# Cross attention with one PSUM bank per row tile, and a projection on turned tiles

**Trace summary.** One profiled execution on the slowest core, in us unless ns is written; L12 is line 12 of the kernel. 1 busy time (PEld: TensorE's weight loads), 2 busy tenths in 40 slices (PEclk: granted clock), 3 DMA queues, 4 the chain that ended last, 5 costly groups with the idle time before them and its releaser, 6 DMA issues. The chain is left out here.

```text
span 2263.7 us, 28383 instructions
## 1 busy us (share of the span) xinstructions
PE 1908.2 (84%) x11706; PEld 991.1 (44%) x11706; DVE 1149.8 (51%) x1358; ACT 913.3 (40%) x1200; POOL 75.2 (3%) x88
## 2 busy tenths in 40 slices
PE   6999997654696588899999999999999998994734
PEld 3344443334464222244454444443544444652522
DVE  4755661634011233355545564554754547874467
ACT  1144446012110211145555455552655545652524
POOL 5000000000102000000000000000000000000000
PEclk9799998776798799999999999999999999997856
DMA  5303221202342200000000000000000000000010
GB/s 158 92 10 97 82 87 56 61 14 80 111 146 88 68 19 28 19 10 20 10 19 10 19 10 20 10 19 10 19 10 19 10 10 1 1 1 14 1 38 19
DMA packets 41937, 86.04 MB, mean 38 GB/s; under 512 B 7192, under 2 KB 26267, under 8 KB 40396
## 3 DMA queue, kind: packets, MB, share of 16 engines
q1 hardware_dynamic: 38828, 64.26, 9.3%
q0 software_dynamic: 2976, 19.93, 2.5%
HBM read 66.74 MB, written 12.06 MB: 35 GB/s over the span
## 5 line engine op out<-in xcount | busy, mean ns | idle before, releaser
L1909 DVE TENSOR_TENSOR a_acc<-a_acc,a_slot 128x1024 f32<-128x1024 f32 x216 | 261.3, 1220 | 351.7 <-ACT a_slot L1824 351.6
L1847 DVE TENSOR_REDUCE a_best_c<-a_duo 128x2 f32<-128x1024 f32 x256 | 300.8, 1218 | 185.8 <-PE a_duo L1679 185.8
L1679 PE MATMUL a_duo<-a_keys,a_query 64*128 64x512 f32 x1024 | 245.1, 598 | 32.0 <-ACT a_value L1786 21.7
L1689 PE MATMUL a_duo<-a_query,a_keys 64*128 64x256 f32 x2048 | 256.0, 389 | 6.1 <-DVE a_duo L1900 5.2
L1833 ACT ACTIVATE a_duo<-a_shift 128x1024 f32<-128x1024 f32 x202 | 207.9, 1029 | 126.1 <-DVE a_best_c L1847 118.0
L1824 ACT ACTIVATE a_slot<-a_duo 128x1024 f32<-128x1024 f32 x224 | 217.1, 1021 | 71.2 <-PE a_duo L1689 71.2
L1651 PE MATMUL a_duo<-a_ctxT,a_wk 128*64 128x512 f32 x1024 | 242.0, 596 | 1.1 <-PEq L1493 1.1
L1656 PE MATMUL a_duo<-a_wv,a_ctxT 128*64 128x512 f32 x1024 | 240.4, 592 | 0.0
L1689 PEld LDWEIGHTS a_duo<-a_query,a_keys 64*128 64x128 f32 x2048 | 187.2, 186 | 109.3 <-issue 83.5
L1703 PE MATMUL a_out<-a_slot,a_value 128*64 128x256 f32 x1792 | 218.7, 386 | 5.3 <-ACT a_slot L1824 5.3
L1441 DVE TENSOR_REDUCE b_best<-b_duo 128x2 f32<-128x1024 f32 x128 | 151.3, 1221 | 126.0 <-PE b_duo L1268 125.6
(11 more groups left out here) (342 smaller groups left out, 1698.6 us busy)
## 6 DMA issues: line engine op xcount, KB each, us to landing
a_ctxT<-ctx_t_in SPq DMA_DIRECT2D x32, 512.0 KB, 3.2
b_lead<-ctx_in POOLq DMA_DIRECT2D x8, 1536.0 KB, 7.0
e_win<-L_ffn_W_in_in SPq DMA_DIRECT2D x8, 1024.0 KB, 6.4
b_ctxT<-ctx_t_in SPq DMA_DIRECT2D x8, 512.0 KB, 6.2
b_kp<-b_ku SPq DMA_DIRECT2D x64, 64.0 KB, 2.5
e_wout<-L_ffn_W_out_in SPq DMA_DIRECT2D x8, 512.0 KB, 7.0
b_lead<-mask_1x1xSxS_fk_in POOLq DMA_DIRECT2D x2, 1536.0 KB, 7.5
inputs<-r_zero SPq DMA_DIRECT2D x1, 2560.0 KB, 7.5
```

The lines of the kernel that those rows point to most:

```text
L1679: mm = pe.matmul(item_duo(t, q)[:, o * CH:(o + 1) * CH], query[rows, g, b * S + q * P:b * S + (q + 1) * P], keys[rows, g, ch * CH:(ch + 1) ...
L1689: mm = pe.matmul(set_duo(turn(b, k), at)[:, o * 512 + i * S:o * 512 + (i + 1) * S], keys[rows, g, k * P:(k + 1) * P], query[rows, g, b * S ...
L1847: dve.tensor_reduce(best_c[:, ch, first + q:first + q + 5:4], item_duo(t, q)[:].rearrange("p (o n) -> p o n", o=2), AX.X, ALU.max).then_in ...
L1909: dve.tensor_tensor(acc[:, at, :], acc[:, at, :], probabilities(b, k, at), ALU.add).then_inc(summed, 1)
```

**Starting point.**

| what | before |
|---|---|
| median time | 2261.36 us |
| profiled execution: its time, its span | 2265.31 us, 2263.7 us |
| first set to last of the first cross attention's copies | 98.95 to 384.21 us |
| projection: first DMA issue to end of last addition | 397.62 to 453.31 us |
| L1441, VectorE's maximum of one bank pair (1024 columns) | 128 x 1221 ns |
| L1363, ScalarE's exponential of one bank pair | 128 x 1021 ns |
| granted clock, 200 to 300 us / 400 to 480 us | 1.00 / 0.71 |
| TensorE busy, 200 to 300 us / 400 to 480 us | 95.89 / 44.62 us |

**Computes.**

```python
qh = _split_heads(q @ wq + bq)          # 16 heads of 16
kh = _split_heads(k @ wk + bk)
vh = _split_heads(v @ wv + bv)
logits = jnp.einsum('bhqd,bhkd->bhqk', qh, kh) * inv_sqrt_dk
logits = logits + mask * -1000000000.0
attn = jax.nn.softmax(logits, axis=-1)
out = jnp.einsum('bhqk,bhkd->bhqd', attn, vh)
out = out.transpose(0, 2, 1, 3).reshape(q.shape[0], -1, D_MODEL)
return out @ wo + bo
```

**Modification.** Each quad and each set becomes four items, one for each row tile, with a PSUM bank of its own out of six in turn; the maxima and the exponentials take 512 columns at a time. In a slot TensorE issues sets 0, 1, 2 and quad 3, then the use of the slot before, then set 3 and quads 0, 1, 2. The projection loads the attention's output by batch, turns each tile of 128 rows so that rows stand on partitions, inverts 16 sums for each row there, scales, turns the tile back and multiplies it by two dense blocks of the output weight; the bias of the values goes through the weight once.

```diff
--- before.py
+++ after.py
-def project_heads(c, H, o_rows, sum_rows, b_v, w_o, b_o, x_from, x, ones, tag):
+def project_heads(c, o_rows, b_v, w_o, b_o, x_from, x, ident, ones, tag):
...
+            sp.dma_start(o[:, 0, :], o_rows.ap()[0]).then_inc(o_in[0], 16)
+            sp.dma_start(wo[:], w_o.rearrange("(k p) n -> p k n", p=P)).then_inc(w_in, 16)
+            sp.dma_start(bv[:], b_v.rearrange("(k p) -> p k", p=P), allow_slow_non_contiguous=True).then_inc(b_in, 16)
+            sp.dma_start(bo[:], b_o.rearrange("(a n) -> a n", a=1)).then_inc(b_in, 16)
+            sp.dma_start(o[:, 1, :], o_rows.ap()[1]).then_inc(o_in[1], 16)
             sp.dma_start(x[:], x_from.rearrange("(t p) d -> p t d", p=P)).then_inc(x_in, 16)
-
-        @block.gpsimd
-        def _(pool):
-            if small:
-                pool.memset(wo[:], 0.0).then_inc(cleared, 1)
-                pool.memset(bv[:], 0.0).then_inc(cleared, 1)
-
-                pool.memset(pick[:], 0.0).then_inc(cleared, 1)
-                pool.wait_ge(cleared, 3)
-                view = pick[:].rearrange("k (j d) -> k j d", j=4)
-                pool.affine_select(out=view, in_=view, compare_op=ALU.not_equal, fill=1.0, base=-16,
-                                   pattern=[[-32, 4], [0, 32]], channel_multiplier=1).then_inc(chosen, 1)
+            for b in range(2, B):
+                sp.dma_start(o[:, b, :], o_rows.ap()[b]).then_inc(o_in[b], 16)
...
         @block.tensor
         def _(pe):
-            if small:
-                pe.wait_ge(o_in, 16)
-                pe.wait_ge(chosen, 1)
-                for i in range(2 * B):
-                    pe.matmul(ps[i][:], pick[:], o[:, i // 2, i % 2 * 512:i % 2 * 512 + 512],
-                              start=True, stop=True).then_inc(spread, 1)
-            pe.wait_ge(w_in, 16 * NW)
-            for t in range(NT):
-                pe.wait_ge(normed, 2 * (t // QT) + 2)
-                if small:
-                    pe.wait_ge(inverted, 2 * t + 2)
+            def turn(t):
+                if t % QT == 0:
+                    pe.wait_ge(o_in[t // QT], 16)
                 for g in range(4):
                     at = g * S + t % QT * P
-                    pe.matmul(ps[t][:, 0:D], on[:, t // QT, at:at + P], wo[:, g, :], start=g == 0, stop=False)
-                pe.matmul(ps[t][:, 0:D], ones[0:1, :], bo[:], start=False, stop=True).then_inc(projected, 1)
+                    mm = pe.transpose(ps[t][:, g * P:(g + 1) * P], o[:, t // QT, at:at + P], ident[:])
+                mm.then_inc(turned, 1)
+            def turn_back(t):
+                pe.wait_ge(scaled, t + 1)
+                for k in range(KT):
+                    mm = pe.transpose(ps[t][:, k * P:(k + 1) * P], on[:, t, k * P:(k + 1) * P], ident[:])
+                mm.then_inc(back, 1)
+            def project(t):
+                pe.wait_ge(dense, t + 1)
+                for k in range(KT):
+                    pe.matmul(ps[t][:, D:2 * D], onT[:, t, k, :], wo[:, k, :], start=k == 0, stop=False)
+                pe.matmul(ps[t][:, D:2 * D], ones[0:1, :], bsum[:], start=False, stop=True).then_inc(projected, 1)
+            turn(0)
+            turn(1)
+            pe.wait_ge(w_in, 16)
+            pe.wait_ge(b_in, 32)
+            for k in range(KT):
+                mm = pe.matmul(ps[NT - 1][0:1, 0:D], bv[:, k:k + 1], wo[:, k, :], start=k == 0, stop=k == KT - 1)
+            mm.then_inc(biased, 1)
+            for t in range(NT):
+                turn_back(t)
+                if t + 2 == NT - 1:
+                    pe.wait_ge(bias_made, 1)
+                if t + 2 < NT:
+                    turn(t + 2)
+                if t == 0:
+                    pe.wait_ge(bias_made, 1)
+                project(t)
+        @block.scalar
+        def _(act):
+            for t in range(NT):
+                act.wait_ge(back, t + 1)
+                act.activation(onT[:, t], ps[t][:, 0:D].rearrange("p (k n) -> p k n", k=KT), ACT.Copy).then_inc(dense, 1)
 
         @block.vector
         def _(dve):
-            dve.wait_ge(o_in, 16 if small else 32)
-            dve.wait_ge(w_in, 16 * NW)
-            for i in range(2 * B):
-                cols = slice(i % 2 * 512, i % 2 * 512 + 512)
-                if small:
-                    dve.wait_ge(spread, i + 1)
-                    dve.reciprocal(inv[:, i // 2, cols], ps[i][:]).then_inc(inverted, 1)
-                    dve.wait_ge(inverted, 2 * i + 1)
-                    dve.tensor_tensor(inv[:, i // 2, cols], inv[:, i // 2, cols], o[:, i // 2, cols],
-                                      ALU.mult).then_inc(inverted, 1)
-                    dve.wait_ge(inverted, 2 * i + 2)
-                    for g in range(i % 2 * 2, i % 2 * 2 + 2):
-                        ins = dve.tensor_scalar(on[:, i // 2, g * S:(g + 1) * S], inv[:, i // 2, g * S:(g + 1) * S],
-                                                bv[:, g:g + 1], None, ALU.add)
-                    ins.then_inc(normed, 1)
-                else:
-                    dve.tensor_tensor(on[:, i // 2, cols], sums[:, i // 2, cols], o[:, i // 2, cols],
-                                      ALU.mult).then_inc(normed, 1)
-            dve.wait_ge(x_in, 16)
-            for t in range(NT):
+            def scale(t):
+                dve.wait_ge(turned, t + 1)
+                heads = ps[t][:].rearrange("p (h r) -> p h r", h=H)
+                dve.reciprocal(inv[:, t, :], heads[:, :, dh]).then_inc(inverted, 1)
+                dve.wait_ge(inverted, t + 1)
+                dve.tensor_tensor(on[:, t, :].rearrange("p (h d) -> p h d", h=H), heads[:, :, 0:dh],
+                                  inv[:, t, :].unsqueeze(2).broadcast_to([P, H, dh]), ALU.mult).then_inc(scaled, 1)
+            def add(t):
                 dve.wait_ge(projected, t + 1)
-                dve.tensor_tensor(x[:, t, :], ps[t][:, 0:D], x[:, t, :], ALU.add).then_inc(added, 1)
+                dve.tensor_tensor(x[:, t, :], ps[t][:, D:2 * D], x[:, t, :], ALU.add).then_inc(added, 1)
+            scale(0)
+            scale(1)
+            dve.wait_ge(biased, 1)
+            dve.tensor_tensor(bsum[:], ps[NT - 1][0:1, 0:D], bo[:], ALU.add).then_inc(bias_made, 1)
+            for t in range(2, NT):
+                scale(t)
+                if t == 2:
+                    dve.wait_ge(x_in, 16)
+                add(t - 2)
+            add(NT - 2)
+            add(NT - 1)
...
+    turn_of = [("set", 0), ("set", 1), ("set", 2), ("quad", 3), ("use", 0), ("set", 3), ("quad", 0), ("quad", 1), ("quad", 2)]
...
     for b in range(B):
         for j in range(SLOTS):
-            order.append(("set", b, j))
             q = b * SLOTS + j + AHEAD
-            if q < B * SLOTS:
-                order.append(("quad", q // SLOTS, q % SLOTS))
-            if b > 0 or j > 0:
-                order.append(("use", b if j else b - 1, (j - 1) % SLOTS))
+            for kind, x in turn_of:
+                if kind == "set":
+                    order.append(("set", b, j, x))
+                elif kind == "quad" and q < B * SLOTS:
+                    order.append(("quad", q // SLOTS, q % SLOTS, x))
+                elif kind == "use" and (b > 0 or j > 0):
+                    order.append(("use", b if j else b - 1, (j - 1) % SLOTS, 0))
             if projections(b, j):
...
-        prob = [sb(f"prob{i}", [P, 4 * S]) for i in range(4)]
+        prob = [sb(f"prob{i}", [P, 2 * S]) for i in range(8)]
...
-        trio = [s.enter_context(nc.psum_tensor(f"{tag}duo{i}", [P, 1024], F32)) for i in range(3)]
+        six = [s.enter_context(nc.psum_tensor(f"{tag}duo{i}", [P, 512], F32)) for i in range(6)]
...
             def room(what, i=0):
 
-                u = pair[what] + i
-                if u >= 3:
-                    pe.wait_ge(*freed[u - 3])
-
-            def queries(g):
+                u = bank[what] + i
+                if u >= 6:
+                    pe.wait_ge(*freed[u - 6])
...
                     pe.wait_ge(keys_in[b % 2][u], 8 * 16 * (b // 2 + 1))
-                for i in range(2):
-                    room(("quad", b, j), i)
-                    for y in range(2):
-                        rows = slice(32 * (2 * i + y), 32 * (2 * i + y) + 32)
-                        mm = pe.matmul(duo(("quad", b, j), i)[:, y * CH:(y + 1) * CH], qp[rows, b, g, q * P:(q + 1) * P],
-                                       kp[b % 2][rows, g, u * CH:(u + 1) * CH], start=True, stop=True)
-                    mm.then_inc(scored, 1)
-
-            def score_set(b, j):
+                room(what)
+                rows = slice(32 * x, 32 * x + 32)
+                pe.matmul(duo(what)[:], qp[rows, b, g, q * P:(q + 1) * P], kp[b % 2][rows, g, u * CH:(u + 1) * CH],
+                          start=True, stop=True).then_inc(scored, 1)
+
+            def score_set(what):
+                b, j, x = what[1:]
                 k, e = j // 2, j % 2
                 if j == 0:
                     pe.wait_ge(max_in[b % 2], 64 * (b // 2 + 1))
```

(216 more changed lines are left out.)

20 lines of the change are left out of this document (10 added, 10 removed).

**Forecast.** It took rings of waits to bound the attention slots and TensorE the new projection. Terms of -25 (slots with quads), +8 (last slots), +3 (first quads) and -18 (projection) sum to -32 us: 2229 us, range 2203 to 2257.

**Outcome.** About level: a run takes 0.31% less time than it did.

The kernel after the change took 2256.95 us, the median of 8 runs (2249.89 to 2262.54), against 2261.86 us of the kernel before in the same sessions: a ratio of 0.9969, 95% interval 0.9955 to 0.9984. That is faster by 4.9 us or 0.3%, under a sixth of the 32 us forecast.

The account below looks back on a forecast made before the run.

Parts of the forecast that it names:

- the reordered attention, forecast to save 14 us: Attention part: 25 us saved in slots with quads, less 8 in the last slots and 3 in the first quads.
- A slot with quads would take 3.75 us, saving 25 us in 46 slots: Attention slots with quads: four row tiles at once shorten each from 4.30 to 3.75 us, about 25 us in all.
- The ring: Slots with quads: use, quad 0 behind set 3, 512-column maximum, quad 3 in the freed bank; 3.75 us.
- The hand-over between bursts, counted as 0.85 us of streaming: Slots with quads: use, quad 0 and quad 3 each counted at 0.85 us, from burst lengths less 0.2 of tail.
- the sum: Whole kernel: -25 + 8 + 3 - 18 = -32 us.
- The last 18 slots would take 2.6 us, 8 us more in all: Slots without quads: set 3 follows the use, next use awaits its exponential; 2.6 us against 2.15, plus 8 in all.
- The first quads would cost 3 us more: First 18 quads, paced by VectorE: the fixed part of twice as many maxima costs 3 us more.
- The projection would take 37 us, 18 less: Projection, 55.7 us before: reciprocals nearly vanish, TensorE sets the pace; 37 us from first issue to end, 18 less.
- The way to a slower kernel: Slots: several records in a row for one row tile hold up others; near 6 us, kernel about 2315; slower 0.11.

**Why the prediction was wrong.**

The forecast was 2229 us, 32 less than before; the kernel took 2256.95 us, 5 less. The main cause: the new projection gives its whole gain (alone it brought the kernel from 2267.28 to 2239.25 us), and the reordered attention, forecast to save 14 us, costs most of it (alone it made 2284.02 us of 2267.28). In the attention, long jobs of VectorE that cost nothing before came to stand in the ring of waits that sets the length of a slot: with the longest of them cut short the kernel took 2236.5 us. Nothing is lost later: the stages behind the projection took 1810.4 us before and 1809.1 us after. That the kernel got faster at all, as forecast, was luck in part: the attention went the other way, and the projection gave 8 us more than was counted for it.

- **A slot with quads would take 3.75 us, saving 25 us in 46 slots.** The ring was named rightly: use, quad 0, its maximum on VectorE, quad 3 in the bank so freed, next use. Reading half the columns in each maximum shortened the slot from 3.99 to 3.87 us. The failing term is the hand-over between bursts, counted as 0.85 us of streaming. In the trace quad 0 starts 1.00 us after the use, and the next use 1.05 us after quad 3; with 1.20 us to the maximum and 0.74 us for it, that is 3.99 us. The kernel before showed the same spacing, 0.99 us from use to set and 1.05 from quad to use. So the two hand-overs cost 0.35 us more than counted. The terms as listed add up to 3.70 us, not 3.75; against the stated 3.75, 0.24 us a slot is 11 us over 46 slots. The Trainium skill, "TensorEngine Tiling (Array Packing)", Key Properties, says: "Mode switching requires drain". The trace agrees at most in part: the changes between matmuls on 32 rows and the use on 128 rows stand 0.99 to 1.05 us behind the start of the last burst, but in the kernel before a quad stood 0.97 us behind a set on the same row tiles, with no change of mode. So most of the missing time is there without a switch, and what the drain costs was not isolated. Nor were the slots alike: with the long jobs cut short the 46 gained 12.5 us, 0.31 in each of 28 plain ones, about 1.2 in each of nine that also project keys or values, while a few at the start and the end of the stretch lost.

- **What was not in the sum: the other jobs in VectorE's queue.** Once a maximum is in the ring, whatever else stands in VectorE's queue is in it too. In seven of the slots VectorE also takes the maximum of a piece of the context's leading rows, 3.34 us (a look). Before, a look only delayed the maxima, and the slots with it stayed at 4.30 us; after, they take 5.77 us where the others take 3.99. Seven such slots lose about 12.7 us. With the looks cut from 3072 to 128 columns (0.28 us) those slots fell back to their length without a look, and the kernel to 2236.5 us, 0.9879 of the kernel before, where the whole change has 0.9969. This is the largest single term, and the one that undid the slots' gain: from first use to use 46 the attention took 229.8 us before, 235.4 after and 217.3 with short looks. Two reductions over the mask (L1396 and L1397, 2.28 us each) do the same once: in the trace after TensorE waits 2.21 us behind them, and that slot and the next take 13.9 us, where they took 9.6; no run shortened these. The Trainium skill, "TensorEngine Tiling (Array Packing)", PSUM Bottleneck, warns that after the row tiles are used at once the emptying of PSUM may become the bottleneck. The trace agrees in kind: the reading of PSUM is what the slot waits for, though not by its sum, since VectorE was busy 63.78 us of the 100 between 200 and 300 us, but by its place in the ring.

- **The last 18 slots would take 2.6 us, 8 us more in all.** Mechanism right, size small: they take 2.80 us against 2.15, mostly by the same hand-over (use to set 3 0.99 us, counted as 0.85; set 3 to its exponential 1.16, counted as 1.10; from there to the next use 0.65, as counted). Between use 49 and use 63 alone that is 9.3 us. With set 3 ahead of the use in these slots that stretch went from 39.3 to 30.3 us and the kernel to 2245.5 us, 0.9903 of before.

- **The first quads would cost 3 us more.** The first use came 3.9 us later in the profiled execution, at 111.98 us; with the attention alone it came at 109.17, and with the projection alone at 106.21 where the kernel before had 108.08, so executions differ by about as much. At the change to the last batch another 5.5 us were lost that the sum did not have, 2.7 with the attention alone. A look delays the maxima there in the kernel before as well; in the profiled execution after the granted clock was 0.50 between 356 and 365 us.

- **The projection would take 37 us, 18 less.** Right in direction, too cautious in size: 29.1 us, 26.6 less. The eight reciprocals went from 26.8 to 2.1 us. The forecast let TensorE's work set the pace; the granted clock was 0.85 over the stage and 1.00 from 430.7 to 451.2 us, and there a tile took 2.60 us, 20.8 us for eight. The last two tiles, which have no tile left to turn ahead, took 2.60 us too, with TensorE idle 0.47 us before the product: what paces a tile is the round of turning back, ScalarE's copy and the product.

- **The way to a slower kernel**, that several records in a row for one row tile hold up the others until a slot takes 6 us, did not come about. In the last slots four records in a row for each of four row tiles took 1.17 us together, and in the kernel before the 16 records of a set, issued in turns between two tiles, 1.16; the plain slot got shorter. What made the attention slower was in the order of the waits.

**What to carry to other kernels.**

When a change gives TensorE finer buffers, write down the new ring from use to use and put in it the whole queue of each engine that frees a buffer, with the long odd jobs in that queue: a job that was free before may now stand in the ring. Take the spacing between bursts from the starts in the timeline, not from the streaming time, where the shape of the matmuls changes. An order that suits slots with two kinds of work should be read again for the slots that have only one.

**What the hardware showed unexpectedly.**

The granted clock went with what paced TensorE. In the stretch of the first quads (scores for row maxima, before the first set), where VectorE's maxima set the pace, the windows (us, TensorE, its weight loads, VectorE, ScalarE, GpSimd busy; clock; DMA) show for the kernel after:

```profile
45.00:80.00 35.00, 35.00 (x105) 16.49 (x103) 20.68 (x35) 5.23 (x7) 2.13 (x1) 0.76 0.44 87
80.00:110.00 30.00, 27.35 (x100) 19.45 (x101) 24.88 (x44) 2.17 (x4) 0.00 (x0) 0.54 0.35 104
```

and for the same kernel with maxima that read 256 of a bank's 512 columns (one run):

```profile
45.00:80.00 35.00, 34.56 (x170) 21.95 (x168) 23.83 (x73) 5.23 (x7) 2.03 (x1) 1.00 0.60 113
```

Counted as busy in both, TensorE got through 105 records in the first 35 us with a clock of 0.76 and 170 with 1.00, and the last of these quads began at 78.5 instead of 99.1 us. So the higher of the two levels (2.4 GHz) was granted for less of the time where TensorE waited longer for VectorE, and the eight records of a key projection between these quads took 6.62 and 5.54 us instead of 3.70 each. That is about 4.8 us of the 20; most of the rest are the maxima themselves, 0.60 us each back to back against 0.33.

Later dips made single slots 1 to 2 us longer and differ between executions. The kernel after in such a stretch:

```profile
290.00:300.00 10.00, 10.00 (x78) 6.03 (x79) 4.38 (x8) 3.08 (x6) 0.00 (x0) 0.66 0.36 146
```

The kernel with looks of 128 columns:

```profile
200.00:300.00 100.00, 99.92 (x933) 61.56 (x929) 58.12 (x96) 53.84 (x98) 3.22 (x6) 1.00 0.34 112
```

In the four profiled executions with the new attention and looks of 3.34 us the clock fell to the lower level (1.2 GHz) eight times between use 14 and use 46. Seven falls came in the slot right behind one with a look, where TensorE had waited for VectorE, and one at the end of such a slot. In the execution with short looks, and in the two with the attention of before, it was 1.00 there throughout. That is one execution of each kernel, and not every look was followed by a fall, so a link is likely but not shown.
